# Edge network of a two-layer GNN: scatters in pairs, addition by column chunk, keys spread by DMA

### What does this kernel compute?

```python
# x: 50000 x 256; src is not sorted, dst is; dims of the MLP: 512 -> 406 -> 323 -> 256
h = concatenate([x[src], x[dst]], axis=-1)
h = tanh(h @ W0 + b0)
h = tanh(h @ W1 + b1)
h = h @ W2 + b2
h = h * (edge_attr_128 @ Wg)
x = layernorm(x + segment_sum(h, src) / maximum(count(src), 1))
```

### What was edited?

Three parts. Scatters go in pairs: the selection runs over two tiles, the first occurrence of a row in the pair takes the sum of both tiles, and later ones are dropped, so rows are unique over a pair; only the first scatter of a pair waits for earlier ones, and GpSimd's order is four gathers, two scatters. The addition is cut into three column chunks and a rest that each give a count of their own; the first chunk stands ahead of two low parts in VectorE's order. The keys come by a broadcast DMA from `src` in DRAM to all partitions, on the queue of the edge features, whose load now also waits for a selection; the transposes that spread them are gone.

```diff
-            sel = alloc(ph, "u_sel", [P, G, P], f32r)
+            sel = alloc(ph, "u_sel", [P, G // 2, 3, P], f32r)
+            prior = alloc(ph, "u_prior", [P, 2 * P])
+            kb = [alloc(ph, f"u_keys{s}", [P, G * P], i32) for s in range(2)]
...
                         need(sp, p_e, g - 1)
+                        need(sp, v_sel, g - 1)
                         load_rows(sp, ed[s], e128, g, last, ed_ld[s])
+                        n = TAIL_TILES * P + TAIL_ROWS if last else G * P
+                        sp.dma_start(kb[s][:, 0:n], src[bass.ds(g * (G * P), n)].partition_broadcast(P)).then_inc(k_ld[s], 16)
...
-                        need(pool, o_st, 16 * (4 * g + j))
+                        if j % 2 == 0:
+                            need(pool, o_st, 16 * (4 * g + j))
...
-                        for j in range(G):
-                            if not late(g, 2):
-                                gather(s, j)
-                            if not early(g, 2):
-                                scatter(g - 2, s, j)
+                        for h in range(G // 2):
+                            for j in (2 * h, 2 * h + 1):
+                                if not late(g, 2):
+                                    gather(s, j)
+                            for j in (2 * h, 2 * h + 1):
+                                if not early(g, 2):
+                                    scatter(g - 2, s, j)
...
-                        if k == 0:
-                            pe.wait_ge(v_sum, g + 1)
+                        pe.wait_ge(v_sum, 4 * g + k + 1)
                         if k == 0:
                             need(pe, v_e, g)
-                        elif k == 1:
-                            need(pe, v_sel, g - 1)
                         else:
-                            pe.wait_ge(v_hk, 4 * g + k - 1)
+                            need(pe, v_hk, 4 * g + k - 1)
...
-                        for j in (2 * h, 2 * h + 1):
-                            acc = CB[:, (j % 2) * D:(j % 2 + 1) * D]
-                            for q in range(2):
-                                o = nc.tensor.matmul(acc, sel[:, j, :], mg[s][q][:, j, :], start=(q == 0), stop=(q == 1))
+                        a, b = 2 * h, 2 * h + 1
+                        terms = [(0, 0, a, q) for q in range(2)] + [(0, 1, b, q) for q in range(2)]
+                        terms += [(1, 2, b, q) for q in range(2)]
+                        for n, (k, m, j, q) in enumerate(terms):
+                            o = nc.tensor.matmul(CB[:, k * D:(k + 1) * D], sel[:, h, m, :], mg[s][q][:, j, :],
+                                                 start=(n in (0, 4)), stop=(n in (3, 5)))
...
-                    def spread(g, s):
...
-                        spread(g, s)
...
+                    def add(g, s, k):
+                        a = slice(k * P, (k + 1) * P)
+                        nc.vector.tensor_tensor(pb[s][:, :, a], pb[s][:, :, a], pa[s][:, :, a], ALU.add).then_inc(v_sum, 1)
+
+                    def add_first(g, s, i):
                         dve.wait_ge(gath[s], 32 * G * (i + 1))
+                        add(g, s, 0)
+
+                    def add_rest(g, s):
+                        add(g, s, 1)
+                        add(g, s, 2)
                         need(dve, a_g, 4 * (g - 1))
...
-                        dve.wait_ge(p_m, g + 1)
+                        dve.wait_ge(k_ld[s], 16 * (i + 1))
...
-                        for j in range(G):
-                            o = nc.vector.scalar_tensor_tensor(sel[:, j, :], TB[1][:, j * P:(j + 1) * P], kf[s][:, j:j + 1],
-                                                               upto[:], ALU.is_equal, ALU.mult, accum_out=cnt[s][:, j:j + 1])
+                        for h in range(G // 2):
+                            a, b = 2 * h, 2 * h + 1
+                            nc.vector.scalar_tensor_tensor(sel[:, h, 0, :], kb[s][:, a * P:b * P], kf[s][:, a:a + 1],
+                                                           upto[:], ALU.is_equal, ALU.mult, accum_out=cnt[s][:, a:a + 1])
+                            o = nc.vector.scalar_tensor_tensor(sel[:, h, 1:3, :].rearrange("p m n -> p (m n)"),
+                                                               kb[s][:, a * P:(b + 1) * P], kf[s][:, b:b + 1], prior[:],
+                                                               ALU.is_equal, ALU.mult, accum_out=cnt[s][:, b:b + 1])
...
                         message(g, s, 3)
+                        if not late(g, 2):
+                            add_first(g + 2, s, i + 1)
                         low_message(g, s, 2)
                         low_message(g, s, 3)
                         if not late(g, 2):
-                            add(g + 2, s, i + 1)
+                            add_rest(g + 2, s)
```

More of the change, by code:

```diff
@@ L1288, in gnn_kernel @@
             ed_ld, gath, o_st = sems("u_e_loaded"), sems("u_gathered"), sem("u_out_added")
-            v_init, v_ix, v_kf, v_sum, v_chain = sem("u_init"), sem("u_rows"), sem("u_keys"), sem("u_sum"), sem("u_chain")
-            p_t, p_e, p_m, p_l, p_q, p_c = (sem("u_transposed"), sem("u_e_transposed"), sem("u_keys_spread"),
+            v_init, v_ix, v_sum, v_chain, k_ld = sem("u_init"), sem("u_rows"), sem("u_sum"), sem("u_chain"), sems("u_keys_loaded")
+            p_t, p_e, p_l, p_q, p_c = (sem("u_transposed"), sem("u_e_transposed"),
                                             sem("u_layer1"), sem("u_layer2"), sem("u_combined"))
@@ L1303, in body @@
                         need(sp, p_e, g - 1)
+                        need(sp, v_sel, g - 1)
                         load_rows(sp, ed[s], e128, g, last, ed_ld[s])
+                        n = TAIL_TILES * P + TAIL_ROWS if last else G * P
+                        sp.dma_start(kb[s][:, 0:n], src[bass.ds(g * (G * P), n)].partition_broadcast(P)).then_inc(k_ld[s], 16)
                     groups(sp, body)
+                    for s in range(2):
+                        sp.wait_ge(k_ld[s], 16 * PAIRS)
                 @block.gpsimd
@@ L1317, in free @@
                         pool.wait_ge(v_ix, g + 1)
-                        need(pool, v_sum, g - 1)
+                        need(pool, v_sum, 4 * (g - 1))
                         need(pool, p_t, 4 * (g - 1))
@@ L1416, in combine @@
                         need(pe, a_y, 2 * g + h)
-                        for j in (2 * h, 2 * h + 1):
-                            acc = CB[:, (j % 2) * D:(j % 2 + 1) * D]
-                            for q in range(2):
-                                o = nc.tensor.matmul(acc, sel[:, j, :], mg[s][q][:, j, :], start=(q == 0), stop=(q == 1))
-                        o.then_inc(p_c, 1)
-                    def spread(g, s):
-                        pe.wait_ge(v_kf, g + 1)
-                        pe.wait_ge(v_hk, 4 * (g + 1 if late(g, 1) else g + 2))
-                        for j in range(G):
-                            o = nc.tensor.transpose(TB[1][:, j * P:(j + 1) * P], kf[s][:, j:j + 1].to_broadcast([P, P]), ident[:])
-                        o.then_inc(p_m, 1)
+                        a, b = 2 * h, 2 * h + 1
[4 more added lines that the diff above has]
+                                                 start=(n in (0, 4)), stop=(n in (3, 5)))
+                        o.then_inc(p_c, 1)
                     def body(g, s, i, last):
@@ L1538, in _ @@
                         c.did(nc.vector.memset(pb[s][:, :, F0:SW], 0.0))
+                    c.did(nc.vector.memset(prior[:, 0:P], 1.0))
+                    c.did(nc.vector.tensor_copy(prior[:, P:2 * P], upto[:]))
                     c.did(nc.vector.memset(h2[0][:, 2, :].bitcast(f32), 1.0))
@@ L1545, in rows @@
                         nc.vector.tensor_copy(ix[s][:], KI[:, :, bass.ds(g * G, G)]).then_inc(v_ix, 1)
-                    def add(g, s, i):
+                    def add(g, s, k):
+                        a = slice(k * P, (k + 1) * P)
+                        nc.vector.tensor_tensor(pb[s][:, :, a], pb[s][:, :, a], pa[s][:, :, a], ALU.add).then_inc(v_sum, 1)
+                    def add_first(g, s, i):
                         dve.wait_ge(gath[s], 32 * G * (i + 1))
+                        add(g, s, 0)
+                    def add_rest(g, s):
+                        add(g, s, 1)
+                        add(g, s, 2)
                         need(dve, a_g, 4 * (g - 1))
@@ L1554, in add @@
                             pb[s][:, :, A0:F0].unsqueeze(2).to_broadcast([P, G, 3, R0]),
[L1555 to L1558, removed]
+                            pa[s][:, :, A0:F0].unsqueeze(2).to_broadcast([P, G, 3, R0]), ALU.add).then_inc(v_sum, 1)
                     def low0(g, s, k):
@@ L1579, in keys, with select @@
                     def keys(g, s):
-                        nc.vector.tensor_copy(kf[s][:], KF[1][:, bass.ds(g * G, G)]).then_inc(v_kf, 1)
-                    def select(g, s):
-                        dve.wait_ge(p_m, g + 1)
-                        need(dve, p_c, 2 * g)
```

(25 more changed lines are left out.)

### What did one profiled run look like?

How to read it: one execution, slowest core, us unless ns; L and a number is a source line. 1 busy time by engine, 2 the same in 40 slices (tenths; PEclk the granted TensorE clock), 3 DMA queues, 4 the chain that set the end, 5 groups by cost and what they waited for, 6 DMA issues and landing times. The chain is left out here.

```text
span 6125.6 us, 98301 instructions
## 1 busy us (share of the span) xinstructions
PE 4456.4 (73%) x23300; PEld 3486.8 (57%) x23300; DVE 3823.7 (62%) x12775; ACT 2747.0 (45%) x6177; POOL 3346.4 (55%) x3119
## 2 busy tenths in 40 slices
PE   7998555555555556647999999798889888898500
PEld 6776222222222334437999998577777777777400
DVE  5666555555555455558898987566666666666464
ACT  1221222222222223325666665566666666666465
POOL 1112555555555556645555554577777777777422
PEclk9999666666666677778999999899999999999855
DMA  5664000000000555549999999565656565665397
GB/s 164 200 200 137 7 7 6 6 6 6 6 6 6 125 149 158 159 138 307 361 357 353 363 356 320 119 127 127 125 126 127 126 127 125 126 127 123 65 373 296
DMA packets 721257, 940.50 MB, mean 154 GB/s; under 512 B 179231, under 2 KB 632856, under 8 KB 708704
## 3 DMA queue, kind: packets, MB, share of 16 engines
q0 software_dynamic: 183840, 376.08, 27.5%
q10 hardware_dynamic: 216893, 321.19, 14.6%
q1 hardware_dynamic: 320471, 242.66, 12.5%
HBM read 514.78 MB, written 425.15 MB: 153 GB/s over the span
## 5 line engine op out<-in xcount | busy, mean ns | idle before, releaser
L1189 PE MATMUL bank<-w0r,n_x1T 128*128 128x406 f32 x4704 | 905.9, 352 | 42.2 <-ACT n_pa L1237 22.4
L1189 PEld LDWEIGHTS bank<-w0r,n_x1T 128*128 128x128 f32 x4704 | 870.7, 190 | 65.7 <-ACT n_pa L1237 41.5
L1328 POOL DMA_INDIRECT out_x<-u_sums,u_row x392 | 649.9, 1658 | 279.9 <-issue 219.4
L576 PE MATMUL bank<-table,ohloT 128*128 128x392 f32 x784 | 480.7, 705 | 422.4 <-issue 266.3
L1381 PE MATMUL bank<-u_h,w1r 128*108 128x512 f32 (+1 forms) x2646 | 733.0, 424 | 0.0
L520 POOL DMA_INDIRECT DS<-by_dst,rank_int x392 | 387.0, 987 | 551.3 <-DVE by_dst L635 433.4
L681 POOL DMA_INDIRECT xg<-XP,m_src x392 | 419.6, 1070 | 262.8 <-DVE m_src L697 150.0
L1381 PEld LDWEIGHTS bank<-u_h,w1r 128*108 128x108 f32 (+1 forms) x2646 | 465.1, 183 | 140.8
L1065 POOL DMA_INDIRECT n_cg<-CT,n_last x392 | 447.1, 1141 | 177.0 <-issue 95.1
L1311 POOL DMA_INDIRECT u_pa<-PA,u_rows x392 | 394.4, 1006 | 181.3 <-issue 110.3
L576 PEld LDWEIGHTS bank<-table,ohloT 128*128 128x128 f32 x784 | 167.7, 251 | 557.5 <-issue 315.6
(11 more groups left out here) (258 smaller groups left out, 10129.2 us busy)
## 6 DMA issues: line engine op xcount, KB each, us to landing
PA<-n_pa ACTq DMA_DIRECT2D x98, 816.0 KB
PB<-n_pb ACTq DMA_DIRECT2D x98, 812.0 KB
XP<-xps POOLq DMA_DIRECT2D x98, 528.0 KB, 4.1
CT<-ct ACTq DMA_DIRECT2D x98, 528.0 KB
n_xp<-XP SPq DMA_DIRECT2D x98, 528.0 KB
xin<-in_x SPq DMA_DIRECT2D x97, 512.0 KB, 4.8
n_x<-in_x SPq DMA_DIRECT2D x97, 512.0 KB
out_x<-n_x ACTq DMA_DIRECT2D x97, 512.0 KB, 5.1
```

The source lines that it names most:

```text
L576: nc.tensor.matmul(B[ub[b]][:, 0:NT], oT[b][:], tab[b][:], start=True, stop=True)\
L1189: o = nc.tensor.matmul(acc, xT[s][p][:, k, e], w0r[q][:, 2 * half + k, :], start=(n == 0), stop=(n == len(terms) - 1))
L1328: pool.indirect_dma_start(out=out, out_offset=bass.IndirectOffsetOnAxis(ap=si[s][:, j:j + 1], axis=0), in_=yo[s][:, j, :], in_offset=None, ...
```

### How fast was the old version?

| what | value |
|---|---|
| median of 3 runs | 6141.45 us (6129.05 to 6154.02) |
| profiled execution | 6127.22 us, span 6125.6 us |
| TensorE, busy | 4456.4 us (73%) |
| VectorE, busy | 3823.7 us (62%) |
| GpSimd, busy | 3346.4 us (55%) |
| ScalarE, busy | 2747.0 us (45%) |
| scatters in the edge network | first at 3900.9, last at 5802.2 us |

### What was expected?

GpSimd was taken to bound the edge network before and after: 1.22 us of a group saved, 0.2 us taken back, about 1.0 us times 98 groups is 100 us, so 6040 us, range 6000 to 6090.

### Faster or slower?

Change in run time: +2.3%.

| | before | after |
|---|---|---|
| median of 10 runs | 6143.43 us (6112.9 to 6154.51) | 6281.55 us (6263.17 to 6306.32) |
| profiled execution | 6127.22 us, span 6125.6 us | 6281.59 us, span 6279.9 us |
| one group of 512 edges, groups 20 to 89 | 19.42 us | 21.44 us |

The ratio is 1.0234, with an interval of 1.021 to 1.0259: the kernel is slower by 2.3%. The edge network has it all, within a microsecond. From the first matmul of group 0 to that of group 97 the trace has 1887.7 us before and 2065.3 us after, 177.6 us more; from there to the end of the last scatter it has 55.9 us before and 33.4 us after, 22.5 us less; the spans differ by 154.3 us.

A forecast was written before the change was run, and what follows sets the result against it.

The forecast's parts named there:

- GpSimd paces the edge network before the change: Edge network before: GpSimd's three instruction kinds plus idle time sum to 19.49 us, against 19.44 us a group; it hardly rests.
- The 0.305 us of extra idle time ahead of each scatter is a wait, and goes: GpSimd's scatters: the excess is a wait for the scatter before; all goes, 4 x 0.305 = 1.22 us of a group.
- 0.2 us taken back for longer GpSimd instructions: GpSimd in the edge network: instructions run longer beside selections that now read from SBUF, estimated at 0.2 us a group.
- With the first chunk ahead, TensorE's idle time nearly vanishes, so TensorE needs about 17.7 us of a group and GpSimd remains the bound: TensorE's wait for the addition: 1.92 us idle nearly vanishes; busy 17.43 us plus small net work makes about 17.7 us.
- The strongest way to slower, edge features landing late: Edge-feature loads, waiting for a selection, land after TensorE asks; 1.5 us stall a group, 6190 us; slower given 0.04 overall.

### Why was the prediction wrong?

The forecast was 6040 us, within 6000 to 6090; measured were 6281.55 us, 2.3% slower than before.

**The main cause.** The waits for landed scatters that the change took out of GpSimd's stream were what let TensorE's completion signals through on time. (GpSimd issues the indirect transfers, gathers of table rows and scatters of sums; ScalarE's gate is its first work on a tile's last layer.) Without them, and with four gathers and two scatters in a row, the signals reach ScalarE late: it starts on the last layer of the third and fourth tile 3.32 and 2.88 us after the matmuls' recorded end, where it was 0.39 and 0.24 us. The last tile's message, the first chunk of the addition and TensorE's next transposes hang on that signal in a row, so a group of 512 edges takes 21.44 instead of 19.42 us. Every kernel fits (tiles of a group count from 0; the delay runs from the recorded end of a tile's last layer on TensorE to the start of its gate):

| GpSimd's stream | delay of tiles 1, 2, 3, us | us per group | ratio |
|---|---|---|---|
| alternating, every scatter waits (before) | 0.16, 0.39, 0.24 | 19.42 | 1 |
| the same, with the rest of the change | 0.12, 0.23, 0.18 | 19.85 | 1.0041 |
| alternating, every second scatter waits | 0.48, 0.42, 0.15 | 18.96 | 0.987 |
| alternating, waits that are always met | 1.11, 2.36, 2.21 | 20.07 | 1.0033 |
| four gathers, two scatters (the change) | 0.78, 3.32, 2.88 | 21.44 | 1.0234 |
| the change, with a wait twice a group that is nearly always met (0.03 us on average) | 0.91, 3.30, 2.72 | 21.41 | 1.0244 |
| the change, with a wait of about 3 us twice a group | 0.19, 0.07, 0.09 | 23.60 | 6452.86 us in a single run, 6088.99 for the kernel before |
| four gathers, two scatters: the pairs alone in the kernel before | 0.74, 3.37, 2.27 | 23.87 | 1.0615 |
| gathers alone, no waits | 0.55, 4.84, 4.68 | 23.45 | 6422.67 us in a single run, 6091.71 for the kernel before |
| gathers alone, a wait of about 3.5 us three times a group | 0.04, 0.04, 0.17 | 19.79 | 6132.75 us in a single run, 6160.76 for the kernel before |

Both orders have on-time signals with waits and late ones without; a scatter isn't needed for it. Shown is that the waits decide on the delay, and that the delay comes with the loss. The cleanest pair is the last two rows: they differ by waits alone, and the kernel with the waits takes 3.66 us less for a group. In the alternating order a second table differs too, and in the change's order a slower pace. Why the chip holds TensorE's signals, and not VectorE's, while GpSimd issues indirect transfers back to back is open, and so is how long a wait must be: in the alternating order 0.35 us on average ahead of every second scatter brought tiles 2 and 3 to 0.42 and 0.15 us (0.479 us idle ahead of a scatter, against 0.305 where no wait lasts).

**Point by point.**

- *GpSimd paces the edge network before the change*: held, though the sum given for it doesn't show it: an engine's busy and idle time always add up to the time of a group, and GpSimd's do so in the kernel after as well (1402.4 / 65.5 = 21.41 us), where it waits for TensorE. What shows it: with the rest of the change in place and GpSimd's old order, taking out every second wait cut 0.85 us of GpSimd's idle time from a group, and the group fell by 0.89 us, from 19.85 to 18.96.
- *The 0.305 us of extra idle time ahead of each scatter is a wait, and goes*: held to the figure; it is 0.305 us after, from 0.610. As a mere cost it was misread: the same waits kept TensorE's signals on time.
- *0.2 us taken back for longer GpSimd instructions*: too much. They take (424.3 + 271.7 + 264.3) / 65.5 = 14.66 us of a group, (480.3 + 290.6 + 280.4) / 72 = 14.60 before.
- *With the first chunk ahead, TensorE's idle time nearly vanishes, so TensorE needs about 17.7 us of a group and GpSimd remains the bound*: this step failed. TensorE is busy 17.91 us, near what was forecast, but idle 3.46 us, where nearly nothing was forecast; the wait for the chunks of the addition alone is 123.4 / 65.5 = 1.88 us, as large as the 1.92 us that should go. Chunk and low parts were put in order on paper as if the message ahead of them started when TensorE's matmuls end; it starts when their signal arrives. The waits that the sum took out as a cost of 1.22 us had no other effect in it.
- *The strongest way to slower, edge features landing late*: did not happen. TensorE waits 3.3 us in all for its transposes of them in a stretch of 65 groups. The time came out slower by a path that the prediction did not have.

Of the 1.93 us by which a group in the window 4200 to 5600 us is longer (21.37 against 19.44), TensorE's idle time has 1.44 and its busy time 0.48. The latter is not more work: with GpSimd's old order put back, and every second wait, the same matmuls were busy 1267.81 / 74 = 17.13 us at a granted clock of 0.97. Part of it is the clock, which fell from 0.97 to 0.94 in that window; how the rest comes about is not shown.

### What carries over to other kernels?

A wait that paces one engine can also be what another engine's signals live on; before taking it out, look at who is served meanwhile, and after it, compare when consumers start with when the producer's record ends. Where indirect transfers are issued in long rows, keep waits for landed ones between them: here half of them in the old order gave 1.3%, waits that are always met in the old order gave nothing (1.0033, with an interval of 0.9993 to 1.0073), and such waits in the new order cost 2.3%. Waits cost time of their own, though: with two of about 3 us a group in the new order, the signals were on time and the kernel took 6452.86 us against 6088.99 before. And an engine with idle time left after its own wait is gone isn't the bound: add up the chain through the signals, not busy times alone.

### What did the runs show of the hardware?

- TensorE's completions reach ScalarE some 5 us late while GpSimd issues indirect transfers without a wait: with eight gathers in a row the gates of the last two tiles start 4.84 and 4.68 us after the recorded ends, with waits between each two 0.04 and 0.17 us. With eight in a row they are on time during the first two gathers of a run and 0.58 us behind during the third, and a held signal was let go while 100 of the run's 512 packets had still to start. Held signals are let go together: three whose matmuls end over 2.74 us by the record came within 0.17 us.
- VectorE's and ScalarE's signals do not show it: 0.01 us in the median, none over 0.04 us, where half of TensorE's (420 of 845) are later than that in the kernel after.
- The granted clock follows such idle time of TensorE. Without scatters, nine matmuls took 2.25 us ahead of an idle time of 4.55 us and 4.19 us behind it. Busy time by engine in the two stretches; the third number from the right is the granted clock:

```profile
4703.30:4705.30 2.00, 2.00 (x11) 1.51 (x10) 0.00 (x0) 0.00 (x0) 1.39 (x3) 1.00 0.49 146
4711.10:4715.20 4.10, 4.10 (x12) 2.93 (x11) 4.10 (x16) 1.50 (x3) 0.00 (x0) 0.50 0.00 0
```

That is 2.4 GHz (1.00) ahead and 1.2 GHz (0.50) behind, so a late signal is paid for twice: by the wait, and by the slower matmuls after it.
